# Window attention behind a group norm: ScalarE's exponential placed between the copies of the first and the second queries

### What does this kernel compute?

```python
x = x + conv(gn(x))
# conv: per window of 49 pixels
qkv = einsum('bcxy,oc->boxy', xw, w_qkv)
scores = einsum('bnhd,bmhd->bnmh', q, k) * scale
attn = softmax(scores, axis=-1)      # the last axis is the HEADS (4), not the keys
out = einsum('bnmh,bmhd->bnhd', attn, v)
out = einsum('bchw,oc->bohw', out, w_proj)
```

### Which lines change?

In the main loop the stage `(exp, -1)` moves from behind `(next_high_part, 2)` to behind `(copy_first_q, 0)`. The same move is made in the last step, which is written out behind the loop. Everything else stays as it is, the other engines' orders too.

```diff
-            steps([(copy_first_k, 0), (copy_first_q, 0), (copy_second_q, 0), (copy_second_k, 0),
-                   (normalise, -2), (copy_attended, -4), (next_high_part, 2), (exp, -1),
+            steps([(copy_first_k, 0), (copy_first_q, 0), (exp, -1), (copy_second_q, 0),
+                   (copy_second_k, 0), (normalise, -2), (copy_attended, -4), (next_high_part, 2),
                    (copy_first_v, -2), (copy_second_v, -2)], NUNIT - 1)
             copy_first_k(NUNIT - 1)
             copy_first_q(NUNIT - 1)
+            exp(NUNIT - 2)
             copy_second_q(NUNIT - 1)
             copy_second_k(NUNIT - 1)
             normalise(NUNIT - 3)
             copy_attended(NUNIT - 5)
-            exp(NUNIT - 2)
             copy_first_v(NUNIT - 3)
```

### What did one profiled run look like?

The page is one execution under the profiler, slowest core; times in us unless marked ns, Lnnn a source line. Parts: engine busy times, 40 slices in busy tenths (PEclk is TensorE's granted clock), DMA queues, the critical chain, the costliest instruction groups (busy, mean ns, idle before and its releaser), DMA issues. The chain is left out here.

```text
span 638.6 us, 42109 instructions; the slowest of 8 cores (637.1 to 638.6 us)
## 1 busy us (share of the span) xinstructions
PE 567.0 (89%) x19213; PEld 522.5 (82%) x19213; DVE 576.0 (90%) x524; ACT 459.7 (72%) x643; POOL 537.5 (84%) x277
## 2 busy tenths in 40 slices
PE   0754187999999999999999999999999999999997
PEld 0553156899999999999999999999999999999985
DVE  3877866899999999999999999999999999999986
ACT  0001006888888888888888888888888888888882
POOL 9002004999999999999999999999999999999993
PEclk9976679999999999999999999999999999999999
DMA  8999910000333333333333333311111111110013
GB/s 240 338 329 329 337 61 1 1 33 36 87 97 101 101 101 101 101 101 101 101 101 101 101 101 101 101 51 51 51 50 50 51 50 50 50 51 37 34 72 112
DMA packets 13276, 64.85 MB, mean 102 GB/s; under 512 B 1472, under 2 KB 3392, under 8 KB 13248
## 3 DMA queue, kind: packets, MB, share of 16 engines
q1 hardware_dynamic: 13248, 64.56, 31.3%
HBM read 38.86 MB, written 25.69 MB: 101 GB/s over the span
## 5 line engine op out<-in xcount | busy, mean ns | idle before, releaser
L317 POOL TENSOR_TENSOR att<-expd,rden 128x1568 f32<-128x1568 f32 x63 | 223.2, 3544 | 0.0
L734 DVE RECIPROCAL rden<-den 128x392 f32<-128x392 f32 x64 | 166.6, 2603 | 12.3 <-POOL den L310 6.6
L283 POOL TENSOR_TENSOR xn_low<-pixels,xn_high 128x784 fp32r<-128x784 f32 x64 | 119.1, 1862 | 41.2 <-ACT xn_high L343 41.2
L303 POOL TENSOR_TENSOR half<-expd 128x784 f32<-128x784 f32 x64 | 121.3, 1896 | 7.7 <-ACT expd L410 7.5
L529 PE MATMUL ps_scores<-queries,keys 32*64 32x49 f32 x8448 | 102.9, 231 | 22.5 <-issue 10.3
L529 PEld LDWEIGHTS ps_scores<-queries,keys 32*64 32x64 f32 x8448 | 96.2, 132 | 30.7 <-issue 30.7
L719 DVE TENSOR_REDUCE smax<-ps_scores 128x392 f32<-128x1568 f32 x64 | 113.8, 1778 | 8.0 <-PE ps_scores L529 8.0
L726 DVE TENSOR_TENSOR expd<-smax,ps_scores 128x1568 f32<-128x1568 f32 x64 | 114.4, 1787 | 2.2
L539 PEld LDWEIGHTS ps_out<-att,values 49*32 49x32 f32 x7936 | 78.5, 105 | 24.7 <-issue 24.7
L410 ACT ACTIVATE expd<-expd 128x1568 f32<-128x1568 f32 x64 | 96.2, 1503 | 0.8 <-DVE expd L726 0.8
L539 PE MATMUL ps_out<-att,values 49*32 49x49 f32 x7936 | 85.4, 213 | 6.6 <-issue 4.2
(11 more groups left out here) (81 smaller groups left out, 977.4 us busy)
## 6 DMA issues: line engine op xcount, KB each, us to landing
pixels<-x SPq DMA_DIRECT2D x47, 784.0 KB, 18.4
out<-pixels SPq DMA_DIRECT2D x30, 784.0 KB, 5.2
out<-pixels SPq DMA_DIRECT2D x8, 196.0 KB, 1.9
pixels<-x SPq DMA_DIRECT2D x4, 196.0 KB, 21.1
w_qkv<-w_qkv_t SPq DMA_DIRECT2D x1, 192.0 KB, 8.1
w_proj<-w_proj_t SPq DMA_DIRECT2D x1, 64.0 KB, 8.2
group<-group_mean SPq DMA_DIRECT2D x1, 64.0 KB, 8.5
```

The source lines that it names most:

```text
L283: pool.tensor_tensor(xn_low[:, u % RING, :], unit_pixels(u), plain(xn_high[:, u % RING, :]), ALU.subtract).then_inc(s_low, 1)
L303: pool.tensor_tensor(half[:, :, :], a[:, 0:2, :], a[:, 2:4, :], ALU.add).then_inc(s_half, 1)
L317: pool.tensor_tensor(att[:, u % RING, :, :], expd[:, u % EXPS, :, :], rden[:, u % 2, :].unsqueeze(1).broadcast_to([P, NH, PN]), ALU.mult). ...
L734: dve.reciprocal(rden[:, u % 2, :], den[:, u % 2, :]).then_inc(s_r, 1)
```

### How fast was the old version?

| what | value |
|---|---|
| time before, median of 3 runs | 643.24 us (642.18 to 643.45) |
| the profiled execution's own time | 640.42 us |
| its span on the slowest core | 638.6 us |
| busy over the span: PE, DVE, ACT, POOL | 567.0, 576.0, 459.7, 537.5 us |
| busy from 400 to 500 us: PE, DVE, ACT, POOL | 97.80, 96.11, 86.32, 99.06 us |
| granted TensorE clock from 400 to 500 us | 1.00 |
| two successive starts of the exponential on ScalarE | 408.02 and 416.29 us |
| idle time of ACT before the copies of second queries, 200 to 600 us | 23.0 us in 48 times |
| idle time of ACT before the copies of first keys, 200 to 600 us | 22.8 us in 48 times |
| near the end: a subtraction ended, the exponential that waited for it began | 618.98 and 619.01 us |

### Faster or slower?

Change in run time: +4.9%.

| what | before | after |
|---|---|---|
| time, median | 643.24 us | 674.98 us |
| ratio of after to before, 95% interval | | 1.0492 (1.0475 to 1.0509) |
| the profiled execution's own time | 640.42 us | 674.54 us |
| span of its slowest core | 638.6 us | 672.7 us |
| busy 400 to 500 us: PE, DVE, ACT, POOL | 97.80, 96.11, 86.32, 99.06 | 93.00, 92.34, 83.36, 95.05 |

The change costs 31.7 us, 4.9%; forecast were 666 us and a range up to 671. One of the changed kernel's four runs was slow, 693.72 us at a granted clock of 0.85 to 0.87 on four cores, and the ratio is taken from the others.

The account below looks back on a forecast made before the run. The prediction took a ring of waits through ScalarE and VectorE, 0.41 us longer than the 8.27 us step, as the bound. Over 59 units: 643.2 + 24 - 1 = 666 us, range 660 to 671.

Parts of the forecast that it names:

- the ring: Steady steps: waits from exponential through ScalarE and VectorE to next exponential, 8.67 to 8.70 us against 8.27 per step.
- the whole loop: The 59 units with the attended copy in the main order: 0.41 us more each, about 24 us.
- the strongest way to the other side: Steady steps: VectorE slides against ScalarE, period stays 8.27 us, total 643 us; within 0.2% was given 0.04.
- the 59 units that have the copy in the main order: Units with the attended copy in ScalarE's main order; the only ones charged 0.41 us each, about 24 us.
- TensorE has no longer ring: On TensorE: no longer ring of waits; scores start about 0.2 us later than before against the attending.
- 1 us back there: At the end: the earlier exponential may give back about 1 us, as the last units no longer queue on GpSimd.
- counted as done 0.4 us before the subtraction: First query copy on ScalarE: done about 0.4 us before the subtraction releases the exponential.

### Why was the prediction wrong: the steady steps came as forecast, the first ones didn't?

**The cause.** The measured loss is 31.7 us (643.24 to 674.98 us). 23.9 us of it lie in the 58 steady steps, which went from 8.27 to 8.68 us each; 5.7 us in the first four steps, 27.25 to 32.94 us; 1.7 us in the last step and the end. The exponential, placed between the copies of first and second queries, joins a ring of waits, a chain in which each instruction waits for the one before it and the first one waits, a step later, for the last: exponential, second queries, second keys, normalisation and attended copy on ScalarE, low part, maximum and subtraction on VectorE, next exponential. By starts in the trace of the changed kernel it has 8.69 us, more than the 8.27 us that a step took before, when VectorE and GpSimd were busy 96 and 99 us of 100.

**The steady steps.** The prediction gave the ring 8.67 to 8.70 us and the whole loop 24 us. Both were measured, 8.69 us and 23.9 us over 58 steps. With the first steps alone put back to the old order the kernel took 668.77 us, 25.6 above before, the loss at the end included. That the ring, and not the place of the instruction alone, sets the period is shown by its length: with the exponential over three heads of four, 0.33 us shorter in the same place, the period fell to 8.41 us and the kernel took 656.25 us. That the subtraction would be done early enough for the ring to open, and the time to stay at 643 us, was given as the strongest way to the other side; it didn't come. A count by VectorE's slack alone, in which the attended copy comes 1.0 us later and VectorE had 0.26 us to spare, would have given 0.74 us per step; measured were 0.41. It leaves out the slack elsewhere in the ring. Before the change the copy of first queries began at 411.78:

```profile
411.78 0.59 ACT L371 ACTIVATE queries<-ps_odd,bias 128x392 f32<-128x392 f32 x1
```

The exponential's new place is free some 0.5 us behind that start, at about 412.3, and the subtraction that it needs had ended at 412.08: another 0.2 us to use up. The length of the whole ring, less 8.27, has all of this in it.

**The failed step: the first steps.** The prediction counted only "the 59 units that have the copy in the main order" and let the steps before them go free, with "TensorE has no longer ring" as its reason. Of the 9.0 us between the forecast of 666 us and the measured 675, this term is 5.7; 2.7 are the end, below. Until the pipeline is full a step is not 8.27 us long: before, the first four took 5.5, 6.3, 7.7 and 7.7 us, as values, attending and projection are still missing. There shorter rings bind. The changed kernel on a core whose clock fell only once:

```profile
105.86 1.53 PE L529 MATMUL ps_scores<-queries,keys 32*64 32x49 f32 x128 [3.32 <-PEq L523]
...
107.43 1.79 DVE L719 TENSOR_REDUCE smax<-ps_scores 128x392 f32<-128x1568 f32 x1 [4.36 <-PE ps_scores L529]
...
109.26 1.79 DVE L726 TENSOR_TENSOR expd<-smax,ps_scores 128x1568 f32<-128x1568 f32 x1
...
111.09 1.50 ACT L410 ACTIVATE expd<-expd 128x1568 f32<-128x1568 f32 x1
...
112.50 0.58 ACT L371 ACTIVATE queries<-ps_even,bias 128x392 f32<-128x392 f32 x1
112.97 0.58 ACT L378 ACTIVATE keys<-ps_odd,bias 128x392 f32<-128x392 f32 x1
...
113.85 1.53 PE L529 MATMUL ps_scores<-queries,keys 32*64 32x49 f32 x128 [1.34 <-PEq L523]
```

The scores of one unit now wait for the exponential of the unit before, which waits for that unit's own scores by way of maximum and subtraction: 113.85 - 105.86 = 7.99 us from scores to scores. From the step that first makes values another ring is longer, this one inside one step:

```profile
119.00 0.59 ACT L371 ACTIVATE queries<-ps_odd,bias 128x392 f32<-128x392 f32 x1
...
119.49 1.50 ACT L410 ACTIVATE expd<-expd 128x1568 f32<-128x1568 f32 x1
...
122.24 1.53 PE L529 MATMUL ps_scores<-queries,keys 32*64 32x49 f32 x128 [1.67 <-PEq L523]
```

The exponential at 119.49 doesn't wait for its subtraction, which had ended at 119.03; it follows the copy of first queries. Behind the scores TensorE now makes values and the projection before the next keys and queries. The copy of first queries comes ahead of the exponential in ScalarE's order, and the second queries and keys, which the next scores need, come behind it. From scores to scores that is 122.24 - 113.85 = 8.39 us. The scores in the kernel before:

```profile
103.33 1.53 PE L529 MATMUL ps_scores<-queries,keys 32*64 32x49 f32 x128 [0.92 <-PEq L523]
...
109.57 1.53 PE L529 MATMUL ps_scores<-queries,keys 32*64 32x49 f32 x128 [0.92 <-PEq L523]
...
117.22 1.53 PE L529 MATMUL ps_scores<-queries,keys 32*64 32x49 f32 x128 [0.92 <-PEq L523]
```

They followed each other at 6.24 and 7.65 us, and the first pair, 97.75 to 103.33, at 5.58. With the change the three distances are 7.97, 7.99 and 8.39 us; that is 4.9 us more, all that this core lost in its first four steps (31.9 us against 27.1). Full steps of 8.27 us hide a ring of 7.99, those of 5.5 to 7.7 don't. The ring of 8.39 is longer even than 8.27; in the steady steps the one of 8.69 covers it. That this is a loss of its own was shown by the new order in the first steps alone: 648.64 us, 5.4 above before, with first four steps of 33.19 us and steady ones of 8.26. It isn't the first exponential's wait alone: with the new order from the third step on, those four steps still took 30.65 us and the kernel 671.67 us, with 7.97 and 8.40 us from scores to scores on a core whose clock stayed at 1.00.

**TensorE's clock.** Its idle time in the first steps grew from 0.92 us before each scores to 3.3 us in one of them, and the clock fell behind it. The changed kernel, slowest core:

```profile
105.00:107.00 2.00, 0.00 (x0) 0.00 (x0) 0.00 (x0) 2.00 (x4) 0.88 (x1) 1.00 0.00 0
...
109.00:111.00 2.00, 1.40 (x8) 1.34 (x5) 1.83 (x2) 0.00 (x0) 1.88 (x2) 0.50 0.04 8
...
125.00:127.00 2.00, 2.00 (x83) 1.91 (x69) 0.96 (x1) 0.64 (x1) 2.00 (x2) 0.56 0.00 0
```

Before, the clock on that core was 1.00 in each of these stretches. Here it fell twice, the second time behind an idle time of 1.68 us, and the first four steps took 34.1 us; on the core above, with one fall and a shorter one, 31.9 us. So about 2 us of the 7 on the slowest core go with the clock, 0.6 in the third step and 1.5 in the fourth. Over the eight cores the mean is 32.9 us, 1.0 above that core: of the 5.7 us most are the rings, and about 1 us goes with the clock. The Trainium skill, in "TensorE: Matmul & The Clock Gate", section "What's actually happening", says that an idle array falls to 1.2 GHz; the trace agrees, with 0.50 in the rows. Eight added matmuls kept the clock at 1.00 where they stood, but they took 5.3 us themselves, so the price of the falls is a reading of cores side by side and not an experiment.

**The end.** The prediction gave 1 us back there. Instead 1.7 us were lost. Of these 0.4 are one more step of 8.69 us. TensorE idles 1.5 us ahead of a late attending at 652.71 us, against 1.0 before, and the clock is 0.58 from 654 to 656 us, where it was 1.00 in the same part before the change. GpSimd didn't run ahead, as its own order makes it wait for a reciprocal (4.34 us at 647.6). No run took the end apart by itself, and the cause of the rest stays open.

**"TensorE has no longer ring"** was right for the changed kernel in its steady steps, but only by 0.1 us: a ring over two steps, subtraction, residual, attending, scores, values, keys and queries, and then the copies, has 17.16 us by an estimate from the rows, 8.58 per step. That it fell short of 8.69 was luck: the copy of first queries was counted as done 0.4 us before the subtraction, and it was done 0.04 us before it (426.72 and 426.76). With the exponential moved to stand behind the second keys, where the ring of one step is a microsecond shorter, this one has 17.78 us, 8.89 per step, and the kernel took 693.48 us, some 10 us of it with falls of the clock. The forecast for that kernel, 643 to 648 us, missed for the same reason as the prediction: a list of rings that wasn't complete.

### What carries over to other kernels?

When an instruction moves within a fixed order on one engine, add up every ring of waits that it joins, those over two steps too, and compare each with the step's length: the excess is paid in every step, and the slack that one row shows doesn't tell it. Do the sum a second time for the steps in which the pipeline fills, since a ring that a full step hides may be longer than a step that lacks half of its stages. A repeating pattern of long and short steps is the mark of a ring over several steps.

### What did the runs show of the hardware that was not expected?

The granted clock of TensorE fell to 0.50 (1.2 GHz) within a few us of idle times of 3.3 us in the first steps, behind one of 1.68 us in the fourth step, and in one steady pair of steps behind an idle time of 1.19 us directly before the attending; in another pair of the same trace (attending at 429.10 us) the same 1.19 us passed without a fall. Both are from the kernel with the exponential behind the second keys. Such falls made single steps of 10.8 us out of 9.4.
